# Thirteen of sixteen key tiles turned on VectorE, the exchange's diagonal copied by GpSimd, gathers in bursts, loops with a branch hint

**Profile.** The page is one execution under the profiler, slowest core; times in us unless marked ns, Lnnn a source line. Parts: engine busy times, 40 slices in busy tenths (PEclk is TensorE's granted clock), DMA queues, the critical chain, the costliest instruction groups (busy, mean ns, idle before and its releaser), DMA issues.

```text
span 3311.9 us, 54697 instructions
## 1 busy us (share of the span) xinstructions
PE 3197.5 (97%) x14467; PEld 1712.9 (52%) x14468; DVE 2543.7 (77%) x2917; ACT 2009.9 (61%) x3525; POOL 1456.5 (44%) x1795
## 2 busy tenths in 40 slices
PE   7799999998999999999999999999999999999998
PEld 3355444565555555555555555555555555555554
DVE  7612443234998989898988999998999998999995
ACT  4312320334776767676766777777777777777775
POOL 4677770013244444444444445544444444444443
PEclk9899999999999999999999999999999999999999
DMA  8613886665998989898988899999999999899997
GB/s 301 265 67 125 310 262 155 220 228 184 235 238 216 230 213 227 215 229 219 230 218 217 218 232 243 264 230 226 235 228 228 230 229 226 219 227 231 225 230 179
DMA packets 342733, 737.33 MB, mean 223 GB/s; under 512 B 129517, under 2 KB 177400, under 8 KB 342160
## 3 DMA queue, kind: packets, MB, share of 16 engines
q1 hardware_dynamic: 311056, 670.55, 77.0%
q0 software_dynamic: 31488, 64.51, 7.0%
HBM read 198.37 MB, written 159.51 MB: 108 GB/s over the span
## 4 chain that ended last, share of the span: by engine, by line
PE 70%; DVE 2%; issue 1%; SPq 1%; DMA 1%; ACT 1%; ACTq 0%; POOL 0%; DVEq 0%; POOLq 0%
PE at_ps L1043 27%; PE at_ps L1073 25%; PE at_ps L1056 9%; PE at_ps L1088 8%; DVE at_half_max L1164 1%; SPq L914 1%; DVE at_blocks L1180 1%; DMA at_moved<-at_blocks 1%; ACT at_prob L1124 0%; DMA at_v<-v_rows 0%; ACT at_scaled L1136 0%; DVE at_neg_max L1169 0%; ACT ahead_xe L1152 0%; POOL at_acc L1003 0%; SPq L905 0%
## 5 line engine op out<-in xcount | busy, mean ns | idle before, releaser
L1164 DVE TENSOR_REDUCE at_half_max<-at_ps 128x1 f32<-128x1024 f32 x1024 | 1206.3, 1219 | 250.0 <-PE at_ps L1043 249.8
L1124 ACT ACTIVATE at_prob<-at_ps,at_neg_max 128x1024 f32<-128x1024 f32 x1024 | 1146.5, 1120 | 333.0 <-DVE at_neg_max L1169 317.5
L1180 DVE STREAM_TRANSPOSE at_blocks<-at_prob 128x1536 f32<-128x1536 f32 x512 | 906.0, 1770 | 1.2 <-ACT at_prob L1124 1.2
L1043 PE MATMUL at_ps<-ahead_k_hl,ahead_q_hh 128*128 128x512 f32 x2048 | 853.9, 417 | 17.7 <-ACT at_prob L1124 10.8
L1003 POOL TENSOR_TENSOR at_acc<-at_acc,at_scaled 128x256 f32<-128x256 f32 x512 | 372.5, 727 | 1063.3 <-ACT at_scaled L1136 1063.2
L1043 PE MATMUL at_ps<-ahead_k_hl,ahead_q_ll 128*128 128x512 f32 x2048 | 809.5, 395 | 0.0
L1073 PE MATMUL at_ps<-at_moved,at_v 128*64 128x512 f32 x3072 | 727.4, 594 | 4.9 <-DMA at_moved<-at_blocks 4.5
L1136 ACT ACTIVATE at_scaled<-at_ps,at_inv 128x256 f32<-128x256 f32 x512 | 242.8, 474 | 354.6 <-PE at_ps L1088 340.4
L1056 PEld LDWEIGHTS at_ps<-keep_ident,at_prob 128*128 128x128 f32 x2048 | 216.1, 141 | 437.5 <-issue 425.9
L1043 PEld LDWEIGHTS at_ps<-ahead_k_hl,ahead_q_hh 128*128 128x128 f32 x2048 | 388.9, 190 | 87.7 <-ACT at_prob L1124 15.2
L1043 PEld LDWEIGHTS at_ps<-ahead_k_hl,ahead_q_ll 128*128 128x128 f32 x2048 | 389.6, 190 | 67.6
(11 more groups left out here) (112 smaller groups left out, 2595.3 us busy)
## 6 DMA issues: line engine op xcount, KB each, us to landing
at_moved<-at_blocks SPq DMA_DIRECT2D x2048, 192.0 KB
ahead_k_hl<-k_parts SPq DMA_DIRECT2D x64, 512.0 KB, 8.0
ahead_q_hh<-q_parts SPq DMA_DIRECT2D x128, 256.0 KB, 6.6
ahead_q_ll<-q_parts SPq DMA_DIRECT2D x128, 256.0 KB, 6.8
xbuf<-pr_zeros SPq DMA_DIRECT2D x32, 512.0 KB, 5.0
q_parts<-pr_part_hi SPq DMA_DIRECT2D x64, 256.0 KB, 2.1
q_parts<-pr_part_lo SPq DMA_DIRECT2D x64, 256.0 KB, 2.4
k_parts<-pr_part_hi SPq DMA_DIRECT2D x64, 256.0 KB, 2.2
```

The costliest lines, as they stand in the source:

```text
L1043: last = nc.tensor.matmul(ps[:, bank, :], q[:, g % 2, j * P:(j + 1) * P], k_hl[:, side, c * CH:(c + 1) * CH], start=first, stop=not first)
L1124: nc.scalar.activation(prob[:, i % 2, half * 1024:(half + 1) * 1024], ps[:, banks[0]:banks[1], :].rearrange("p b c -> p (b c)"), ACT.Exp, ...
L1164: nc.vector.tensor_reduce(half_max[:, i % 2, half:half + 1], ps[:, banks[0]:banks[1], :], AX.XY, ALU.max).then_inc(max_step, 1)
L1180: nc.vector.transpose(blocks[:, parity, :, j, :, :].rearrange("p c t k -> p t c k"), prob[:, (s["s"] - 1) % 2, 0:MOVED * P].rearrange("p ( ...
```

**Starting point.**

- time, median of 3 (lowest to highest): 3307.43 us (3306.46 to 3313.37)
- profiled execution: time, span: 3313.61 us, 3311.9 us
- TensorE matmul busy: 3197.5 us (97%)
- VectorE busy: 2543.7 us (77%)
- ScalarE busy: 2009.9 us (61%)
- GpSimd busy: 1456.5 us (44%)
- VectorE's transpose, 128x1536, 512 times: 906.0 us, 1770 ns each
- exchange `blocks` to `moved`: 2048 DMAs of 192 KB
- chain that ended last: TensorE 70% (scores 27%, product with V 25%, transposes 9%, projection 8%)

**Reference program.**

```python
B, T, D, H, Dh = 2, 2048, 256, 16, 64
Q = einsum('btd,hkd->bthk', xn, W_Q) + b_Q      # K and V alike
scores = einsum('bqhk,bshk->bhqs', Q, K) / sqrt(Dh)
attn = softmax(scores, axis=-1)
out_h = einsum('bhqs,bshk->bqhk', attn, V)       # sum over the 2048 keys s
out = einsum('bqhk,hdk->bqd', out_h, W_O) + b_O
yp = ye[slot] * w                                # 8 rows of the experts' output for each token
routed = sum of a token's 8 rows
result = x + out + routed + shared
```

**Change tried.** VectorE turns 13 key tiles instead of 12, and TensorE 3 instead of 4; the four quarters of the product with V hold 3, 5, 4 and 4 key tiles. The four DMAs of a group that carry a block to its own partitions are replaced by four GpSimd copies of 32 partitions, two in each of two slots, and the 12 that stay carry 13 key tiles; TensorE and VectorE wait for the copies too. GpSimd gathers four row sets in slot 3 and four in slot 7, and adds two each in slots 8, 11, 12 and 15. The hardware loops get a hint for their back edge.

```diff
...
-MOVED = 12
+MOVED = 13
 TURNED = NS - MOVED
 PV_LAG = 2 * GT
 OUT_LAG = 3 * GT + 1
 LAST = OUT_LAG + TILES
-PV_PLACES = ((12, 16), (0, 4), (4, 8), (8, 12))
+PV_PLACES = ((13, 16), (0, 5), (5, 9), (9, 13))
+FETCHED, ADDED = 3, (8, 11, 12, 15)
...
                 yield dict(
                     s=s, h=h, head=head, tile=tile, scores=s < TILES, side=side, pair=pair,
                     out_side=1 - side if s < OUT_LAG else side, out_pair=pair - 1 if s < OUT_LAG and not side else pair,
+                    diag=(head * GROUPS + (s - 5) // GT, (s - 5) // GT % 2, (s - 5) % GT)
+                    if (not opens or s >= 5) and s < TILES + 5 and (s - 5) % GT < 2 else None,
...
                     body(b, 0, s)
-                with eng.Fori(0, H // 2 - 1) as i:
+                with nc.Fori(0, H // 2 - 1, engines=[eng.engine], hint_back_edge=True) as i:
                     for u in (1, 2):
                         for s in slots(b, (i, u)):
                             body(b, (i, u), s)
...
         def exchanges(head, g):
 
-            return (head * (GROUPS // 2) + g // 2 + 1) * (QD * QD * 16)
+            return (head * (GROUPS // 2) + g // 2 + 1) * (QD * (QD - 1) * 16)
...
-                for turn in range(QD):
+                for turn in range(1, QD):
                     for r, c in zip(ACROSS, ACROSS[turn:] + ACROSS[:turn]):
                         sp.dma_start(moved[c * 32:(c + 1) * 32, g % 2, r, :, :, :],
                                      blocks[r * 32:(r + 1) * 32, g % 2, c, :, :, :]
@@ -964,30 +968,40 @@
...
-            def routed(b, s):
-
-                k, h, n = s["s"] % K, s["h"], s["head"]
-                part = k // (K // 2)
-                if s["s"] < K:
-                    if k == 0:
-                        tile = b * TILES + h
-                        nc.gpsimd.tensor_copy(g_index[:, :], keep["index"][:, bass.ds(tile, 1), :]
-                                              .rearrange("p a k -> p (a k)"))
-                        nc.gpsimd.tensor_copy(g_gain[:, :], keep["gain"][:, bass.ds(tile, 1), :]
-                                              .rearrange("p a k -> p (a k)")).then_inc(g_staged, 1)
-                        wait_apart(pool, g_staged, n + 1, pool_waits)
+            def fetch(b, s):
+
+                h, n, half = s["h"], s["head"], s["s"] // GT
+                if half == 0:
+                    tile = b * TILES + h
+                    nc.gpsimd.tensor_copy(g_index[:, :], keep["index"][:, bass.ds(tile, 1), :]
+                                          .rearrange("p a k -> p (a k)"))
+                    nc.gpsimd.tensor_copy(g_gain[:, :], keep["gain"][:, bass.ds(tile, 1), :]
+                                          .rearrange("p a k -> p (a k)")).then_inc(g_staged, 1)
+                    wait_apart(pool, g_staged, n + 1, pool_waits)
+                for k in range(half * K // 2, (half + 1) * K // 2):
                     nc.gpsimd.indirect_dma_start(
                         out=row(k), out_offset=None, in_=scr["ye"][:, :],
                         in_offset=bass.IndirectOffsetOnAxis(ap=g_index[:, k:k + 1], axis=0),
-                        bounds_check=SLOTS, oob_is_err=True).then_inc(gathered[part], 16)
-                    return
-                if k % (K // 2) == 0:
-                    wait_apart(pool, gathered[part], n * 64 + 64, pool_waits)
+                        bounds_check=SLOTS, oob_is_err=True).then_inc(gathered[half], 16)
+
+            def routed(b, s, first):
+
+                h, n = s["h"], s["head"]
                 into = acc[:, bass.ds(h, 1), :].rearrange("p a d -> p (a d)")
-                nc.gpsimd.tensor_scalar(row(k), row(k), g_gain[:, k:k + 1], None, ALU.mult).then_inc(g_scaled, 1)
-                wait_apart(pool, g_scaled, n * K + k + 1, pool_waits)
-                nc.gpsimd.tensor_tensor(into, into, row(k), ALU.add).then_inc(g_added, 1)
-                wait_apart(pool, g_added, n * K + k + 1, pool_waits)
+                for k in (first, first + 1):
+                    nc.gpsimd.tensor_scalar(row(k), row(k), g_gain[:, k:k + 1], None, ALU.mult).then_inc(g_scaled, 1)
+                    wait_apart(pool, g_scaled, n * K + k + 1, pool_waits)
+                    nc.gpsimd.tensor_tensor(into, into, row(k), ALU.add).then_inc(g_added, 1)
+                    wait_apart(pool, g_added, n * K + k + 1, pool_waits)
+
+            def diagonal(group, parity, half):
+
+                wait_apart(pool, blocks_done, GT * (group + 1), pool_waits)
+                wait_apart(pool, pv_done, GT * (group - 1), pool_waits)
+                for r in (2 * half, 2 * half + 1):
+                    nc.gpsimd.tensor_copy(moved[r * 32:(r + 1) * 32, parity, r, :, :, :],
+                                          blocks[r * 32:(r + 1) * 32, parity, r, :, :, :]).then_inc(diag_done, 1)
+                wait_apart(pool, diag_done, QD * group + 2 * half + 2, pool_waits)
 
             def body(b, h, s):
                 i = s["s"]
@@ -1017,8 +1031,15 @@
                         load_base(0, t)
                 if h == 0 and i == K:
                     pool.wait_ge(base_loaded[0], 64 * b + 16)
-                if i < TILES:
-                    routed(b, s)
+                if i in (FETCHED + 2, FETCHED + GT + 2):
+                    part = i // GT - 1
+                    wait_apart(pool, gathered[part], s["head"] * 64 + 64, pool_waits)
+                if s["diag"]:
+                    diagonal(*s["diag"])
+                if i in (FETCHED, FETCHED + GT):
+                    fetch(b, s)
+                if i in ADDED:
+                    routed(b, s, 2 * ADDED.index(i))
 
             over_heads(pool, body)
 
@@ -1065,6 +1086,7 @@
                     pe.wait_ge(copied, GT * (group + 1))
                     wait_pos(pe, oT_done, group)
                 else:
+                    pe.wait_ge(diag_done, QD * (group + 1))
                     pe.wait_ge(exchanged[parity], exchanges(s["head"] - (1 if s["s"] < PV_LAG else 0), g))
                 pe.wait_ge(v_loaded[place], 16 * (s["head"] + (1 if s["s"] >= PV_LAG else 0)))
                 for t in tiles:
@@ -1176,7 +1198,8 @@
                 back = 1 if s["s"] == 0 else 0
                 dve.wait_ge(early_exp, s["tile"])
                 if j == 0:
-                    wait_pos(dve, exchanged[parity], exchanges(s["head"] - back, g) - QD * QD * 16)
+                    wait_pos(dve, exchanged[parity], exchanges(s["head"] - back, g) - QD * (QD - 1) * 16)
+                    wait_pos(dve, diag_done, QD * (group - 1))
                 nc.vector.transpose(blocks[:, parity, :, j, :, :].rearrange("p c t k -> p t c k"),
                                     prob[:, (s["s"] - 1) % 2, 0:MOVED * P].rearrange("p (t c k) -> p t c k", c=QD, k=32)
                                     ).then_inc(blocks_done, 1)
```

More of the change, by code:

```diff
@@ L826, in attend @@
         exchanged = m.sems("exchanged", 2)
+        diag_done = m.sem("diag_done")
         turned = m.sem("turned")
```

**Effect.** The kernel now needs 1.4% more time.

The changed kernel takes 3356.62 us (median of 6; 3351.14 to 3360.01) against 3309.71 us for the kernel before beside it (median of 6): a ratio of 1.0139, 95% interval 1.0126 to 1.0152, 47 us slower. The profiled execution has a span of 3350.1 us.

What follows compares the result with a forecast made beforehand. TensorE was taken to set the attention stage's time, busy 727.1 of 730 us. The sum was 3307 - 54 (transpose) + 110 (grouping) - 18 (loop branch) = 3345 us, range 3280 to 3368.

Steps and rivals of the forecast that it cites:

- One transpose less, 54 us: Attention stage, TensorE: removing one of four transposes a slot saves 0.105 us each, 54 us over 512 slots.
- Tiles without a partner, 110 us: Product with V on TensorE: groups of 3 and 5 leave lone tiles costing a pair's 0.86 us; 110 us more.
- The hint, 18 us back: Loop's branch: TensorE loses 20.4 us in six unexplained waits; the forecast allowed 18 us back.
- GpSimd's copies have slots to spare: Work moved to GpSimd in the attention stage: its copies fit in spare slots; no time was added to the sum.
- A fifth less exchange traffic touches almost no wait: Exchange DMAs in the attention stage: a fifth less traffic touches almost no wait; the sum has no term for it.
- The other side of the forecast: Product with V: one tile's two passes run together, odd groups cost nothing, 3235 us; faster by over 0.2% had chance 0.22.

**Why the prediction was right.**

It forecast 3345 us, slower, within 3280 to 3368; measured were 3357 us, 47 us above the kernel before. The main cause is the unequal grouping of the product with V. Even and odd key tiles stream side by side, about 0.86 us a pair; a quarter of three tiles takes as long as one of four, and a quarter of five 0.85 us longer, so that a tile alone costs what a pair does. With the quarters of the kernel before cut into 4, 3, 5 and 4 tiles and nothing else changed, it took 3408 us instead of 3308, 101 us more (interval 92 to 105). That outweighs all that the change gains.

The four terms measured about 101 us for the grouping, 67 us back for the transpose, 17 us back for the hint and 30 us for GpSimd in the second batch, 47 us; the forecast had 110, 54, 18 and nothing, 38 us. So that the total came so close is partly luck: the 30 us that it had at nothing met 9 us too much for the grouping and 13 us too little for the transpose. The terms come from different kernels and need not add, as the point on GpSimd shows.

Point by point:

- *One transpose less, 54 us.* Right. A slot with four tiles fell from 4.73 to 4.62 us, 0.11 us. The slot that opens a group fell by 0.20 us (4.83 to 4.63). Against the kernel with only the quarters regrouped, a plain head (16 slots, no loop's end or back edge near) fell from 79.6 to 77.5 us, 67 us over 32 heads, 13 more than the sum had.
- *Tiles without a partner, 110 us.* Right in mechanism: with the quarters regrouped alone, 5.59 us against 4.73 for the slot with five, no gain for the slot with three. The run measured 101 us; its plain heads give 32 x 3.4 = 109. Most of the difference is at the back edges of the second batch's loop, which cost 6 us before and nothing measurable in that kernel.
- *The hint, 18 us back.* Right in size, wrong in make-up. The hint alone measured 17 us less (3291 against 3308). The sum had counted only TensorE's 20.4 us of unexplained waits. The back edges (the loop's jumps back) cost 37 us, 31 of them in the first batch, because at each of those six TensorE stood for 2.95 to 3.76 us and its granted clock then fell: 20.4 us of standing, and about 11 us of slow clock behind it. At the second of them it stood for 3.65 us and the granted clock was 0.57 over the next 4 us (of its two levels of 1.2 and 2.4 GHz, the lower for most of that stretch). The hint takes the 37 us away and brings about 20 us back in the heads behind the loops' ends, where ScalarE, VectorE and GpSimd stand for 3.8 to 7.5 us with nothing that the profile names. That the allowance of 18 us met the net of the two is luck. The Trainium skill, Runtime: NRT & Kernel Launch, Instruction fetch mechanics, says that a taken branch to code outside the loaded window waits for a fetch. The traces fit that at the back edges: at each of the six a packet of an instruction queue starts within 0.6 us of the beginning of TensorE's stall; with the hint the packets of those queues fell from 189 to 76, with none left inside the first loop, and the stalls went.
- *GpSimd's copies have slots to spare.* This step failed for the second batch. There GpSimd runs one slot later than in the first, so its burst of gathers is issued behind the exchange's DMAs; in the head that was read the copy that waits for the burst's last gather starts 7.0 us after that gather's issue has ended instead of 3.5. That the order behind the exchange is what makes it late is a reading of these rows; no run changes the order alone. GpSimd waits for the gather before the next copy (5.14 us), so the adds come late, ScalarE waits for them (155 us in 103 waits between 2300 and 3100 us, 0.9 us in the first batch from 1145 to 1870), and TensorE's heads take 78.7 to 81.3 us instead of 77.5: 30 us. With all 16 exchange DMAs kept, no GpSimd copies, and gathers and adds where they were, the second loop's heads went back to 77.5 us, but the kernel still took 3352 us, since about 25 us more went at the loops' ends and 6 us more in the tail; so taking the whole GpSimd part out moved the time by less than the runs resolve. Which of its pieces, the copies or the gathers in bursts, costs the 30 us was not separated.
- *A fifth less exchange traffic touches almost no wait.* True for the change's own grouping, and only for that (with the traffic put back as above, the loops' heads still took 77.5 us): its first quarter needs no exchanged tile. With quarters of 4, 4, 4 and 4, whose first needs one, the kernel took 3340 us with the diagonal on GpSimd, 60 us of it waiting for those copies, and 3493 us with the diagonal in the exchange, waiting for the exchange. The unequal quarters are the price at which the thirteenth tile leaves TensorE without making its data urgent, and the price is above the 67 us that it saves.

The other side of the forecast, that the two passes of one tile run together and unequal groups are free (3235 us), is refuted by the 3408 us of the kernel with only its quarters regrouped.

Open: what the stalls at the loops' ends are, and why they differ between kernels. A version in which the copies don't wait for the gathers was not tried, nor one that moves two key tiles instead of one (14 on VectorE, quarters of 2, 6, 4 and 4), which would leave no tile without a partner.

**What to carry to other kernels.**

Where two small matmuls share the array, count the work of a stretch in pairs, and check every regrouping for tiles that stay alone before counting what it saves. An engine with little to spare in a slot can run on time or a slot late, and stay late, as GpSimd did here from the change of batch to the end of the second loop: look whether what it waits for is issued before or behind the bulk transfers. A hint on a loop's branch should be judged by the code behind the loop too.

**What the runs showed of the hardware.**

- A loop's back edge cost a head 4.5 to 6.9 us in the first batch (part of it idle, the rest a slow clock) and 0.7 to 1.7 us in the second; the body is the same. In the first loop the instruction queues started 85 packets between 1000 and 1930 us, in the second 27 between 2290 and 3160 us, and with the hint none in either.
- A burst of four gathers released GpSimd's copy 3.5 us after its last issue had ended when the exchange began at its end, and 7.0 us after when the exchange began ahead of it (one head of each batch).
- GpSimd copied 32 partitions of 1664 elements in 1.57 us, and VectorE's transpose grew from 1770 to 1903 ns for the thirteenth tile, a little less than a twelfth; beside the copies VectorE's reductions stayed at 1218 ns (1219 before).
